# Block of gated scan attention and 8-expert MoE: attention's steps in another order, output product two steps behind, early routing of 24 tiles

## The chip, the core and the metric

One core of a Trainium2 chip. The metric is the device time of one execution in microseconds, the lower the better. Inputs and output lie in HBM; weights and tokens are float32.

## The reference

Four sequences of 1,024 tokens, width 256. A conditioning vector gives shifts, scales and gates (`sa, ca, ga, sb, cb, gb`) for each sequence.

```python
h = layernorm(x) * (1 + ca) + sa
q, v, gate = h @ Wq.T, h @ Wv.T, silu(h @ Wg.T)
state = scan over tokens: state = lam * state + v
y = layernorm(q * state) * ln_gamma + ln_beta
x = x + ga * ((y * gate) @ Wo.T)
h = layernorm(x) * (1 + cb) + sb
probs = softmax(h @ router + bg); top 2 of 8 experts, gates made to sum to 1
each expert takes its first 1229 (token, choice) pairs, all first choices before all second choices
x = x + gb * sum over choices of gate * (gelu(h @ W1[e] + b1[e]) @ W2[e] + b2[e])
```

## The kernel before

**Products.** A float32 operand is split in a high part (`hhi`, `zghi`, `W1hi`) and the rest (`hlo`, `zglo`, `W1lo`), both in float32's fast matmul format, and `product` adds three matmuls for each pair of operands. ScalarE makes the high parts, VectorE or GpSimd the rest.

**Attention.** The 4,096 tokens are 32 tiles of 128, worked in 16 groups g of two tiles (`GROUPS` = 16). Each engine runs the same `sweep` over steps s = -2 to 18, its own `step(s, r)` written out by hand; in one step it works on several groups at once. Semaphores alone tie the engines, and each engine takes its instructions in order. A group goes this way: statistics of x (`stats`, VectorE, step g-2), their reciprocal root (`rstd`, GpSimd: `ve`, `nm`, `rs`, `nr`), `xn` (ScalarE), transpose into bank BX (TensorE, `turn`), modulation `h32` and `hhi` (ScalarE), `hlo` (VectorE), the V, Q and G projections (`project`, 12 matmuls each), the scan into `state`, `ysb` = Q * state, its transpose, statistics of y, `yn`, its transpose, `z`, the gated `zg`, `zghi`, `zglo`, the output product (bank BO), `x1` = X + product with its statistics, then `h2_rows` (normalize, times, plus), transpose, `h2T`, the router's logits and `LG`. The roots of x(s+2) and y(s) are one set of instructions on GpSimd (`rstd` "xy"). In steps 0 to 3 GpSimd also scales Wo for one sequence (`scale_wo`: `wos`, then, behind ScalarE's `wohi`, `wolo`).

In before, a step on VectorE is: scan(s), `zg`(s-1), `ysb`(s), LG(s-3), x statistics (s+2), `zglo`(s-1), y statistics (s), `hlo`(s+1), `x1`(s-1) with statistics. On TensorE: V(s), transpose of yn(s-1), Q(s), logits(s-3), transpose of y(s), of xn(s+1), G(s), output product(s-1), transpose of h2(s-2). On ScalarE: `z`(s-1), `xn`(s+1), `zghi`(s-1), `h32` and `hhi`(s+1), gate(s), `yn`(s), `h2T`(s-2). SyncE loads X and weights and stores GB rows, x1 and h2 of each group in order.

**Tables.** `select` picks the first and second expert of a range of tiles. Then the counts over all 64 (choice, tile) columns (two matmuls), running sums, each pair's place (`pos`), the one-hot matrices of 8 sets of 8 columns (`ohlo`, `oheq`, `ohcp`), and 64 small matmuls that add them up to the table of slots; out of it come the gather table `gidx` and the scatter table `sidx`. `spin(n)` is n matmuls on unused data beside the waits.

**Experts.** Each of the 8 experts takes ten tiles of gathered rows in chunks of 4, 3 and 3 tiles: transpose (`rows`), high and low part (`rows_hi`, `rows_lo`), 8 blocks of W1 with gelu on ScalarE and the split on VectorE, then W2, the gates, and a scatter with addition. Between chunks ScalarE and VectorE split the next expert's W1 and W2, which SyncE loads; it issues the loads of expert 1 after it has seen all gathers of expert 0.

Of the kernel before, what the change touches and what calls it, by code (L numbers as in the profile page):

```python
# [28 lines left out]
def adaln_block(nc, x, attn_wT, ln_gamma, ln_beta, beta_ch, router_w, router_b, w1, b1, w2, b2, cT, wmod, out):  # L29
# [28 lines left out]
    TA = TILES - 3 * TG  # L58
# [16 lines left out]
    with keep:  # L75
# [14 lines left out]
        NC = E * ET  # L90
        xg0 = sb("xg0", [P, ET, DR])
# [4 lines left out]
        JC = 8  # L96
        iob = sb("iob", [P, P, JC], BF16, srt)
        tabc, tabv, tabe, tabo, tabg, tabs = (sb(n, [P, NC], F32, srt)
# [80 lines left out]
        nrs = {"xy": two("nr_xy", [P, 2, TG])}  # L179
# [24 lines left out]
        csum = sb("csum", [P, J + 1, E], F32, sr)  # L204
        posa = sb("posa", [P, J, E], F32, sr)
        posb = sb("posb", [P, J, E], F32, sr)
        pos = sb("pos", [P, J], F32, sr)
        e10 = sb("e10", [P, J], F32, sr)
        past = sb("past", [P, J], F32, sr)
        colb = sb("colb", [P, J], F32, sr)  # L210
        posi = sb("posi", [P, J], I32, sr)
        hii = sb("hii", [P, J], I32, sr)
        hif = sb("hif", [P, J], F32, sr)
        lof = sb("lof", [P, J], BF16, sr)
        col = sb("col", [P, J], BF16, sr)
# [15 lines left out]
        for halves, name in ((W2hi, "W2hi1"), (W2lo, "W2lo1")):  # L231
# [4 lines left out]
        gcur = [sb(f"gcur{o}", [P, ET], I32, sf) for o in range(2)]  # L236
        scur = sb("scur", [P, ET], I32, sf)
# [78 lines left out]

        def at(o, c, a=0, b=None):

            first = (((0, 4, 0), (3, 0, 4))[o][c]) * P
            return slice(first + a, first + (CHUNKS[c][2] if b is None else b))  # L320

# [10 lines left out]
        def sweep(eng, step):  # L332

            for s in range(-2, 4):
                step(s, s % 2)
            with eng.Fori(2, GROUPS // 2 - 1) as i:
                step(2 * i, 0)
                step(2 * i + 1, 1)  # L340
            for s in range(GROUPS - 2, GROUPS + 3):
                step(s, s % 2)
# [4 lines left out]
        def stats(eng, n, g, r, src):  # L347
# [6 lines left out]
            if n == "h":  # L354
                need(eng, s_rs["h"], 3 * (g - 1))
            else:
                need(eng, s_rs["xy"], scaled_x(g - 2) if n == "x" else scaled_y(g - 2))
# [12 lines left out]
        def rstd(eng, n, r, kinds, done):  # L370
# [6 lines left out]
            if n == "xy":  # L377
                eng.wait_ge(s_rs[n], done + 3)
                eng.tensor_tensor(nrs[n][r][:, kinds], nm, rs, ALU.mult).then_inc(s_rs[n], 1)

        def h2_rows(eng, g, q):

            eng.wait_ge(s_rs["h"], 3 * g + 3)
            hold(eng)
            for t in range(TG):
                eng.tensor_scalar(xn2[q][:, t, :], x1[q][:, t, :], of(nms, "h", q)[:, t:t + 1],
                                   of(rss, "h", q)[:, t:t + 1], ALU.add, ALU.mult).then_inc(s_xn2, 1)
# [22 lines left out]
        def _(sp):  # L410
# [57 lines left out]
            for c, (_, n, _) in enumerate(CHUNKS):  # L468
                sp.wait_ge(s_gat[0][c], 16 * n)
# [19 lines left out]
        def _(pool):  # L489
# [48 lines left out]
            def split_first(i):  # L538

                if i < KD:  # L540
                    pool.wait_ge(s_w1, 16)
                    pool.wait_ge(s_w1hi, i + 1)
                    pool.tensor_tensor(W1lo[:, i, :], W1raw[:, i, :], f32(W1hi[:, i, :]), ALU.subtract)\
                        .then_inc(s_w1lo, 1)
                else:
                    i -= KD
                    h = slice(i * KF // 2, (i + 1) * KF // 2)
                    pool.wait_ge(s_w2, 16)
                    pool.wait_ge(s_w2hi, (i + 1) * WP // 2)
                    pool.tensor_tensor(W2lo[0][:, h, :], W2raw[:, h, :], f32(W2hi[0][:, h, :]), ALU.subtract)\  # L550
                        .then_inc(s_w2lo, WP // 2)

            def step(s, r):
                g, q = s - 2, r
                if has(g):
                    need(pool, s_h2, TG * (g - 1))
                    pool.wait_ge(s_mv["h"], TG * g + TG)
                    hold(pool)
                    rstd(pool, "h", q, slice(0, 1), 3 * g)
                    if not (isinstance(g, int) and g == GROUPS - 1):  # L560
                        h2_rows(pool, g, q)

# [17 lines left out]
            pool.wait_ge(s_h2, TG * GROUPS)  # L580
            for i in range(4):
                split_first(i)
# [9 lines left out]
            for n in range(0, J // JC, 2):  # L592
# [27 lines left out]
            def scatter(e, c):  # L620
                t0, n, _ = CHUNKS[c]
                if isinstance(e, int) and e == 0:
                    pool.wait_ge(s_idx, 1)
# [783 lines left out]
```

## Time and profile before

| | us |
|---|---|
| median of 3 runs | 668.2 (668.0 to 672.2) |
| profiled execution | 666.3 |
| its span | 664.6 |
| TensorE busy | 595.9 (90%) |
| VectorE busy | 459.2 (69%) |
| GpSimd busy | 395.2 (59%) |
| ScalarE busy | 270.8 (41%) |

The span runs from the first instruction to the last; the execution has 1.7 us around it. Busy shares are means over stages with different limits, so a stage is read from its own stretch. All other numbers of this text come from the profiled execution, with times counted from the start of its span.

### The profile page before, as it was taken

The page shows a single profiled execution, that of the slowest core. Times are in us where ns is not written, and L with a number is a line of the kernel's source. Part 1 is how long each engine was busy: PE and PEld are TensorE (multiplying, and loading weights), DVE is VectorE, ACT ScalarE, POOL GpSimd, SP SyncE. Part 2 cuts the span into 40 slices and gives each one's busy share as a digit, 9 for nine tenths or more (in the row PEclk, how much of TensorE's full clock was granted, in tenths as well). Part 3 has the DMA queues.
Part 4 walks back from the last instruction along what each step waited for, and adds up shares of the span by engine and source line. Part 5 has one row for each costly group of instructions (what it writes and reads, how often), then busy time and mean ns, then how long its engine had stood idle before and what let it go on. Part 6 is the DMA issues. An engine that isn't in the chain of part 4 may idle for free.

```text
span 664.6 us, 12419 instructions
## 1 busy us (share of the span) xinstructions
PE 595.9 (90%) x4086; PEld 552.6 (83%) x4086; DVE 459.2 (69%) x1059; ACT 270.8 (41%) x481; POOL 395.2 (59%) x462
## 2 busy tenths in 40 slices
PE   4877788888847978999999999999999999999994
PEld 2666788888845556998998998998998998999994
DVE  2775777777776814777877767987668877677653
ACT  4356565665541403543443423443415243433210
POOL 5278877877858447066565557666566754562223
PEclk9899999999976677999999999999999999999997
DMA  7469122122220127247347347557348455332213
GB/s 256 148 205 331 49 95 83 59 95 73 71 95 18 3 72 239 86 78 208 74 65 209 63 74 217 112 87 215 72 70 227 81 145 141 73 60 47 24 22 37
DMA packets 54298, 72.66 MB, mean 109 GB/s; under 512 B 9048, under 2 KB 45788, under 8 KB 53984
## 3 DMA queue, kind: packets, MB, share of 16 engines
q0 software_dynamic: 17488, 31.16, 24.4%
q1 hardware_dynamic: 35920, 39.16, 17.9%
q10 hardware_dynamic: 832, 1.58, 0.7%
q8 instruction: 35, 0.57, 0.4%
q14 instruction: 23, 0.19, 0.1%
HBM read 47.84 MB, written 24.04 MB: 108 GB/s over the span
## 4 chain that ended last, share of the span: by engine, by line
PE 64%; DVE 11%; POOL 9%; issue 9%; ACT 3%; DMA 2%; DVEq 1%; ACTq 0%; POOLq 0%; SPq 0%
PE psum L326 19%; PE psum L328 18%; PE psum L327 18%; PE psum L947 3%; PE psum L962 3%; PE psum L846 2%; POOL rs_xy L376 2%; DVE glo L1325 2%; DMA wraw<-attn_wT 1%; ACT z L692 1%; DVE W1lo L1308 1%; DVE st_y L351 1%; DVE ghi L1323 1%; DVE ysb L1154 1%; ACT yn L733 1%
## 5 line engine op out<-in xcount | busy, mean ns | idle before, releaser
L633 POOL DMA_INDIRECT out<-yb,scur x77 | 123.8, 1608 | 146.2 <-DVE yb L1297 134.5
L775 ACT ACTIVATE g<-psum,b1c 128x512 f32<-128x512 f32 (+2 forms) x168 | 101.7, 613 | 131.2 <-PE psum L328 127.3
L326 PE MATMUL psum<-W2hi,ghi 128*128 128x256 f32 (+1 forms) x536 | 151.9, 283 | 0.9 <-DVE yu L1293 0.9
L328 PE MATMUL psum<-W2hi,glo 128*128 128x256 f32 (+1 forms) x536 | 151.5, 283 | 0.0
L327 PE MATMUL psum<-W2lo,ghi 128*128 128x256 f32 (+1 forms) x536 | 151.2, 282 | 0.0
L326 PE MATMUL psum<-hThi,W1hi 128*128 128x512 f32 (+3 forms) x336 | 119.8, 356 | 2.9 <-issue 2.9
L328 PE MATMUL psum<-hThi,W1lo 128*128 128x512 f32 (+3 forms) x336 | 117.4, 349 | 0.0
L327 PE MATMUL psum<-hTlo,W1hi 128*128 128x512 f32 (+3 forms) x336 | 117.1, 348 | 0.0
L615 POOL DMA_INDIRECT xg<-token_rows,gcur x80 | 91.5, 1144 | 40.0 <-POOL gcur L608 21.8
L1325 DVE TENSOR_TENSOR glo<-g,ghi 128x512 fp32r<-128x512 f32 (+2 forms) x168 | 100.6, 599 | 5.8
L326 PEld LDWEIGHTS psum<-W2hi,ghi 128*128 128x128 f32 (+1 forms) x536 | 101.1, 189 | 1.8 <-DVE yu L1293 1.6
L327 PEld LDWEIGHTS psum<-W2lo,ghi 128*128 128x128 f32 (+1 forms) x536 | 101.3, 189 | 0.2
L328 PEld LDWEIGHTS psum<-W2hi,glo 128*128 128x128 f32 (+1 forms) x536 | 101.0, 188 | 0.0
L1323 DVE CAST ghi<-g 128x512 fp32r<-128x512 f32 (+2 forms) x168 | 66.2, 394 | 32.3 <-ACT g L775 30.5
L1293 DVE TENSOR_TENSOR yu<-psum,b2r 128x256 f32<-128x256 f32 x80 | 33.7, 422 | 69.4 <-PE psum L328 62.8
L326 PEld LDWEIGHTS psum<-hThi,W1hi 128*128 128x128 f32 x336 | 64.0, 190 | 8.3 <-issue 3.3
L328 PEld LDWEIGHTS psum<-hThi,W1lo 128*128 128x128 f32 x336 | 63.8, 190 | 5.3
L327 PEld LDWEIGHTS psum<-hTlo,W1hi 128*128 128x128 f32 x336 | 64.0, 191 | 4.7
L766 ACT ACTIVATE hThi<-psum 128x512 fp32r<-128x512 f32 (+2 forms) x48 | 22.0, 512 | 100.2 <-PE psum L962 76.8
L326 PE MATMUL psum<-hhi,whi 128*128 128x256 f32 x192 | 58.6, 305 | 2.2 <-issue 2.2
L327 PE MATMUL psum<-hlo,whi 128*128 128x256 f32 x192 | 54.7, 285 | 0.0
L328 PE MATMUL psum<-hhi,wlo 128*128 128x256 f32 x192 | 54.7, 285 | 0.0
(176 smaller groups left out, 1066.9 us busy)
## 6 DMA issues: line engine op xcount, KB each, us to landing
W1raw<-w SPq DMA_DIRECT2D x8, 1024.0 KB, 4.9
W2raw<-w SPq DMA_DIRECT2D x8, 1024.0 KB, 9.7
X<-x SPq DMA_DIRECT2D x16, 256.0 KB, 3.3
token_rows<-GB SPq DMA_DIRECT2D x16, 256.0 KB, 2.8
out<-x SPq DMA_DIRECT2D x16, 256.0 KB, 2.2
token_rows<-h SPq DMA_DIRECT2D x16, 256.0 KB, 2.6
out<-zeros SPq DMA_DIRECT2D x1, 1280.0 KB, 7.5
xg<-token_rows,gcur POOLq DMA_INDIRECT x80, 3.8
```

The source lines that it names most:

```text
L326: eng.matmul(dst, lh, rh, start=(i == 0), stop=False)
L327: eng.matmul(dst, lh, rl, start=False, stop=False)
L328: mm = eng.matmul(dst, ll, rh, start=False, stop=(i == n - 1))
L615: pool.indirect_dma_start(out=xg[o][:, t, :], out_offset=None, in_=rows_dram, in_offset=bass.IndirectOffsetOnAxis(ap=gcur[o][:, t:t + 1].b ...
L633: pool.indirect_dma_start(out=out, out_offset=bass.IndirectOffsetOnAxis(ap=scur[:, t:t + 1].bitcast(U32), axis=0), in_=yb[:, t, :], in_off ...
L766: act.activation(hThi[:, k, at(o, c)], psum[:, 6 + k, 0:n], ACT.Copy).then_inc(s_thi, 1)
L775: act.activation(g32[m % NG][:, 0:n], psum[:, m % 4, 0:n], ACT.Gelu_apprx_tanh, bias=b1c[:, e, m:m + 1]).then_inc(s_gelu, 1)
L947: mm = pe.matmul(psum[:, 2, 0:2 * NC], ohlo[:, n, :, j], ohcp[:, n, :, :, j].rearrange("p a c -> p (a c)"), start=(n == 0 and j == 0), sto ...
L962: tr = pe.transpose(psum[:, 6 + k, i * P:(i + 1) * P], xg[o][:, t0 + i, k * P:(k + 1) * P], ident[:])
L1293: v.tensor_tensor(u[0:M, :], psum[0:M, 4 + (TILES_BEFORE[c] + i) % 2, 0:D], b2r[0:M, e, :], ALU.add).then_inc(s_yu, 1)
L1323: v.tensor_copy(ghi[:, m, at(o, c)], g32[m % NG][:, 0:n]).then_inc(s_ghi, 1)
L1325: v.tensor_tensor(glo[:, m, at(o, c)], g32[m % NG][:, 0:n], f32(ghi[:, m, at(o, c)]), ALU.subtract)\
```

## The change

Attention: each engine's step has a new order, and the tail of a group comes a step later. VectorE: scan(s), `x1`(s-2) with statistics, `ysb`(s), `hlo`(s+1), `zg`(s-1), x statistics (s+2), y statistics (s), `zglo`(s-1), LG(s-4). TensorE: V(s), output product(s-2), transpose of xn(s+1), Q(s), transpose of yn(s-1), G(s), transpose of y(s), of h2(s-3), logits(s-4). ScalarE: `xn`(s+1), `yn`(s-1), `h32`, `hhi`(s+1), `z`(s-1), gate(s), `zghi`(s-1), `h2T`(s-3), `xn2`(s-2). GpSimd: `h2_rows`(s-3), the roots of h (s-2), then of x and y. The sweep has one step more. The normalizing part of `h2_rows` (`xn2`) goes from GpSimd to ScalarE; for the last group `last_rows` on VectorE fuses it. In step 0 `mod_rows(BH, 1)` comes ahead of `ysb`.

Routing: `TA` is 24 tiles (26 before). The first choice of these tiles is selected in step 16, their counts are two matmuls of step 16, and their places come at its end (`positions`). Their three sets of one-hots (`NE` = 3) have buffers of their own; sets 0 and 1 are made ahead of the late counts, set 2 behind the late places, and ScalarE makes both products of them (one and eight instructions). The second choice of these tiles is selected after the sweep. GpSimd's shares of the one-hot products and of W1's and W2's first split go to VectorE.

First expert: the first two tiles of rows have a semaphore of their own; they are transposed, split and multiplied with the first four blocks of W1 ahead of the other two tiles. The copies of the index tables (`gcur`, `scur`) are gone.

```diff
@@ GpSimd step
+                g = s - 3
+                if has(g) and not (isinstance(g, int) and g == GROUPS - 1):
+                    h2_rows(pool, g, q)
+                g = s - 2
                 if has(g):
-                    need(pool, s_h2, TG * (g - 1))
+                    need(pool, s_xn2, TG * (g - 1))
                     pool.wait_ge(s_mv["h"], TG * g + TG)
-                    rstd(pool, "h", q, slice(0, 1), 3 * g)
+                    rstd(pool, "h", r, slice(0, 1), 4 * g)
...
-            for i in range(4):
-                split_first(i)
@@ ScalarE step, the order (before: z, xn, zghi, h32, hhi, gate, yn, h2T, wohi)
+                g = s - 1
+                    act.wait_ge(s_rs["xy"], scaled_y(g))
+                    need(act, s_ynT, g - 1)
+                    for t in range(TG):
+                        act.activation(yn[q][:, t, :], bank(BY)[:, t, :], ACT.Identity,
+                                       bias=of(nrs, "y", q)[:, t:t + 1],
+                                       scale=of(rss, "y", q)[:, t:t + 1]).then_inc(s_yn, 1)
...
+                g = s - 2
+                if has(g) and not (isinstance(g, int) and g == GROUPS - 1):
+                    act.wait_ge(s_rs["h"], 4 * g + 4)
+                    need(act, s_h2, TG * (g - 1))
+                    hold(act)
+                    for t in range(TG):
+                        act.activation(xn2[r][:, t, :], x1[r][:, t, :], ACT.Identity,
+                                       bias=of(nrs, "h", r)[:, t:t + 1],
+                                       scale=of(rss, "h", r)[:, t:t + 1]).then_inc(s_xn2, 1)
@@ TensorE step, ahead of Q
+                g = s + 1
+                if has(g):
+                    pe.wait_ge(s_xn, TG * (g + 1))
+                    need(pe, s_h32, KD * g)
+                    need(pe, s_lgs, g - 5)
+                    turn(bank(BX), xn[q], q).then_inc(s_xT, 1)
+                g = s
+                if has(g):
+                    need(pe, s_y, g)
+                    project(0, g, r, s_q, bank(BQ))
+                g = s - 1
+                if has(g):
+                    pe.wait_ge(s_yn, TG * (g + 1))
+                    need(pe, s_z, KD * g)
+                    turn(bank(BN), yn[q], q).then_inc(s_ynT, 1)
+                if isinstance(s, int) and s == GROUPS:
+                    pe.wait_ge(s_ohd, 1)
...
+                    first = OH[:, 0:TA, :].rearrange("p j e -> p (j e)")
+                    pe.matmul(psum[:, BV, 0:TA * E], before[:], first, start=True, stop=True).then_inc(s_cnt0, 1)
+                    pe.matmul(psum[:, BV, TA * E:2 * TA * E], onesb[:], first, start=True, stop=True).then_inc(s_cnt0, 1)
@@ TensorE, tables
             pe.wait_ge(s_w1hi, 1)
-            spin(10)
+            spin(4)
+            slots(0)
             pe.wait_ge(s_ohd, 4)
...
+            pe.matmul(psum[:, BX, 0:JL * E], before[:], late, start=True, stop=True).then_inc(s_cnt, 1)
+            pe.matmul(psum[:, BY, 0:JL * E], onesb[:], late, start=True, stop=True).then_inc(s_cnt, 1)
+            for n in range(1, NE):
+                slots(n)
+            spin(8)
+            for n in range(NE, J // JC):
+                mm = slots(n)
             mm.then_inc(s_slots, 1)
             spin(24)
@@ VectorE step
+                if isinstance(s, int) and s == 0:
+                    mod_rows(BH, 1)
                 g = s
                 if has(g):
                     v.wait_ge(s_q, g + 1)
...
                 g = s - 1
                 if has(g):
+                    v.wait_ge(s_z, KD * (g + 1))
+                    v.wait_ge(s_gate, g + 1)
+                    need(v, s_zghi, g - 1)
+                    v.tensor_tensor(zg[q][:], z[q][:], gate[q][:], ALU.mult).then_inc(s_zg, 1)
+                g = s + 2
+                if has(g) and not (isinstance(s, int) and s == -1):
+                    x_stats(g, r)
+                g = s
+                if has(g):
+                    v.wait_ge(s_yT, g + 1)
+                    stats(v, "y", g, r, [bank(BY)[:, t, :] for t in range(TG)])
@@ VectorE, tables
+            select(slice(0, TA), 1)
+            v.wait_ge(s_iob, 1)
+            onehot(0)
             for k in range(TOPK):
                 select(slice(TA, TILES), k)
...
+            onehot(1)
             v.wait_ge(s_cnt, 2)
...
+            positions(TA, JL, by_tile(psum[:, BX, 0:JL * E], JL), by_tile(psum[:, BY, 0:JL * E], JL), late_pos, late_of)
+            for n in range(2, J // JC):
+                onehot(n)
@@ TensorE, first expert, chunk 0
+                if q == 0:
+                    pe.wait_ge(s_thif, KD)
+                    pe.wait_ge(s_tlof, KD)
+                    for m in range(2):
+                        columns(psum[:, m, :], slice(m * P, (m + 1) * P), 0, FIRST * P, None)
+                    rows(e, o, c)
+                    for m in range(2, 4):
+                        columns(psum[:, m, :], slice(m * P, (m + 1) * P), 0, FIRST * P, None)
+                    pe.wait_ge(s_thi, KD)
+                    pe.wait_ge(s_tlo, KD)
+                    for m in range(4):
+                        columns(psum[:, m, :], slice(m * P, (m + 1) * P), FIRST * P, n, s_w1ps)
+                    rows(e, o, c + 1)
+                    hidden(full, range(KF // 2, KF))
```

## Rows read from the trace of the kernel before

**Rows 1.** Page part 2, TensorE's clock by fortieths; windows: length, busy, clock, DMA share, GB/s
```profile
PEclk9899999999976677999999999999999999999997
...
115.00:125.00 10.00, 8.75 (x74) 8.43 (x73) 7.80 (x21) 6.17 (x12) 7.80 (x14) 1.00 0.23 78
```

**Rows 2.** Timeline of GpSimd, 20 to 190 us: start, duration, instruction, count
```profile
24.61 1.04 POOL L376 TENSOR_TENSOR rs_xy<-ve_xy,neghalf 128x4 f32<-128x4 f32 x1
...
26.15 1.41 POOL L533 TENSOR_TENSOR wos<-wraw,MB 128x256 f32<-128x256 f32 x2
...
74.02 1.04 POOL L376 TENSOR_TENSOR rs_xy<-ve_xy,neghalf 128x4 f32<-128x4 f32 x1
...
164.52 1.04 POOL L376 TENSOR_TENSOR rs_xy<-ve_xy,neghalf 128x4 f32<-128x4 f32 x1
...
183.65 0.71 POOL L376 TENSOR_TENSOR rs_xy<-ve_xy,neghalf 128x2 f32<-128x2 f32 x1
```

**Rows 3.** Timeline of all engines over one step; in brackets idle before, releaser
```profile
111.76 0.76 DVE L351 BATCH_NORM_STATS2 st_y<-psum 128x6 f32<-128x256 f32 x2
...
112.25 0.63 ACT L722 ACTIVATE hhi<-h 128x512 fp32r<-128x512 f32 x1
...
113.22 0.55 POOL L373 TENSOR_SCALAR ve_xy<-mv_xy 128x4 f32<-128x4 f32 x1
...
115.52 1.02 ACT L733 ACTIVATE yn<-psum,nr_xy,rs_xy 128x256 f32<-128x256 f32 x2 [2.14 <-POOL nr_xy L379]
...
116.59 0.66 PE L846 MATMUL psum<-ident,yn 128*128 128x128 f32 x4 [0.95 <-ACT yn L733]
...
117.29 1.02 ACT L692 ACTIVATE z<-psum,bcol,gcol 128x256 f32<-128x256 f32 x2 [0.26 <-PE psum L846]
...
118.34 0.78 DVE L1148 TENSOR_TENSOR zg<-z,gate 128x512 f32<-128x512 f32 x1 [0.66 <-ACT z L692]
...
118.53 0.96 PE L885 MATMUL psum<-rw,h2T 128*128 128x8 f32 x8
...
119.05 0.68 DVE L1154 TENSOR_TENSOR ysb<-psum,state 128x512 f32<-128x512 f32 x1
...
120.05 0.76 DVE L351 BATCH_NORM_STATS2 st_x<-X 128x6 f32 x2 [0.24 <-issue]
...
121.22 0.66 DVE L1169 TENSOR_TENSOR zglo<-zg,zghi 128x512 fp32r<-128x512 f32 x1
```

**Rows 4.** Timeline of TensorE and of VectorE, step 0
```profile
19.65 1.88 PE L834 MATMUL psum<-wm,sct 128*4 128x512 f32 x4
...
23.39 0.38 DVE L1063 COPY modraw<-psum 4x256 f32<-4x256 f32 x1
```

**Rows 5.** Timeline of TensorE, two gaps
```profile
26.22 0.55 PE L326 MATMUL psum<-hhi,whi 128*128 128x256 f32 x1 [2.24 <-issue]
...
48.30 0.66 PE L846 MATMUL psum<-ident,h 128*128 128x128 f32 x4 [2.01 <-POOL h L399]
```

**Rows 6.** Timeline of VectorE and, last, of TensorE, the tables
```profile
203.12 0.18 DVE L1158 TENSOR_TENSOR LG<-psum,rb 128x16 f32<-128x16 f32 x1 [3.68 <-PE psum L885]
...
204.19 2.31 DVE L1111 TENSOR_TENSOR rt_sc<-rt_eq,erank 128x48 f32<-128x48 f32 x1
...
211.52 1.54 DVE L1219 TENSOR_TENSOR_SCAN csum<-onesj,psum 128x64 f32<-128x64 f32 x8 [0.48 <-PE psum L939]
...
216.59 0.49 DVE L1239 TENSOR_TENSOR oheq<-iob,col 128x640 bf16<-128x640 bf16 x1
...
219.00 18.75 PE L947 MATMUL psum<-ohcp,ohlo 128*128 128x160 bf16 x64 [0.91 <-POOL ohcp L595]
```

**Rows 7.** Timelines of GpSimd, TensorE and ScalarE, the first expert
```profile
244.43 1.00 POOL L615 DMA_INDIRECT xg<-token_rows,gcur  x1 [0.30 <-issue]
...
252.95 0.76 PE L326 MATMUL psum<-hThi,W1hi 128*128 128x512 f32 x1 [2.70 <-issue]
...
269.28 2.19 ACT L790 ACTIVATE W2hi<-W2raw 128x512 fp32r<-128x512 f32 x4 [1.18 <-DMA W2raw<-w]
```

More of the change, by code:

```diff
@@ L178, in adaln_block @@
         rss = {n: two(f"rs_{n}", [P, len(n), TG]) for n in ("xy", "h")}
-        nrs = {"xy": two("nr_xy", [P, 2, TG])}
+        nrs = {n: two(f"nr_{n}", [P, len(n), TG]) for n in ("xy", "h")}
         def of(tiles, n, r):
@@ L332, in sweep @@
         def sweep(eng, step):
-            for s in range(-2, 4):
+            for s in range(-2, 6):
                 step(s, s % 2)
-            with eng.Fori(2, GROUPS // 2 - 1) as i:
+            with eng.Fori(3, GROUPS // 2 - 1) as i:
                 step(2 * i, 0)
                 step(2 * i + 1, 1)
-            for s in range(GROUPS - 2, GROUPS + 3):
+            for s in range(GROUPS - 2, GROUPS + 4):
                 step(s, s % 2)
@@ L376, in rstd @@
             eng.tensor_tensor(rs, ve, neghalf[:, kinds], ALU.pow).then_inc(s_rs[n], 1)
-            if n == "xy":
-                eng.wait_ge(s_rs[n], done + 3)
-                eng.tensor_tensor(nrs[n][r][:, kinds], nm, rs, ALU.mult).then_inc(s_rs[n], 1)
+            eng.wait_ge(s_rs[n], done + 3)
+            eng.tensor_tensor(nrs[n][r][:, kinds], nm, rs, ALU.mult).then_inc(s_rs[n], 1)
         def h2_rows(eng, g, q):
[L383 to L387, printed above, removed]
             if isinstance(g, int) and g == 0:
@@ L923, in step @@
                     need(pe, s_h2Ts, g)
-                    turn(bank(BH), h2[r], r).then_inc(s_h2T, 1)
+                    turn(bank(BH), h2[q], q).then_inc(s_h2T, 1)
+                g = s - 4
+                if has(g):
+                    pe.wait_ge(s_h2Ts, g + 1)
+                    need(pe, s_lgs, g)
+                    pe.wait_ge(s_h32, KD * (min(g + 6, GROUPS) if isinstance(g, int) else g + 6))
+                    for t in range(TG):
+                        for k in range(KD):
+                            mm = pe.matmul(psum[:, BX, t * E:(t + 1) * E], h2T[r][:, k, t * P:(t + 1) * P], rw[:, k, :],
+                                           start=(k == 0), stop=(k == KD - 1))
+                    mm.then_inc(s_lg, 1)
             sweep(pe, step)
@@ L964, in rows, with first_rows @@
                 tr.then_inc(s_tr, 1)
+            def first_rows():
+                pe.wait_ge(s_first, 16 * FIRST)
+                for k in range(KD):
+                    for i in range(FIRST):
+                        tr = pe.transpose(psum[:, 6 + k, i * P:(i + 1) * P], xg[0][:, i, k * P:(k + 1) * P], ident[:])
+                tr.then_inc(s_trf, 1)
             def up(e, o, c, held):
@@ L1353, in expert @@
                         outputs(e, o, 1)
+            for i in range(2):
+                h = slice(i * KF // 2, (i + 1) * KF // 2)
+                v.wait_ge(s_w2hi, (i + 1) * WP // 2)
+                v.tensor_tensor(W2lo[0][:, h, :], W2raw[:, h, :], f32(W2hi[0][:, h, :]), ALU.subtract)\
+                    .then_inc(s_w2lo, WP // 2)
             v.wait_ge(s_idx, 1)
```

454 lines of the change are left out of this document (232 added, 222 removed).

## The prediction, made before the changed kernel ran

> **What bounds the kernel now.** I read the windows first. Three stretches add up to the span: attention to about 190 us, the building of the index tables to about 250 us, the experts to the end. In the experts TensorE is busy nearly all the time, and the change leaves their matmuls alone. So look at the first two. In the attention loop TensorE is busy 8.75 us of 10, VectorE and GpSimd 7.8 each [rows 1]: no engine is full, so the length of a step is set by a ring of waits. The cadence is in GpSimd's reciprocal roots: step 0 at 24.61, step 4 at 74.02, step 13 at 164.52, step 15 at 183.65 [rows 2]. That is 12.35 us a step while Wo is being scaled (four steps), then 90.50/9 = 10.06.
>
> The ring is read in the timeline by following one chain from `st_y` until `st_y` comes again [rows 3]. `st_y` to `ve_xy` 1.46 (VectorE's aggregate, then GpSimd finishing an h2 row); to `yn` on ScalarE 2.30; to yn's transpose 1.07; to `z` 0.70; to `zg` 1.05; to `ysb`, which stands behind `zg`, 0.71; to `st_x` 1.00 (the logits' add and the queue); to `zglo` 1.17; to the next `st_y` about 0.58. Sum 10.04, which is the cadence.
>
> **The loop after, step by step.** In the new order `ysb` no longer stands behind `zg`. That would cut the ring, but two other orders close it again. On TensorE the transpose of xn(s+1) now stands ahead of Q(s), and the transpose of yn(s-1) behind Q(s). And xn(s+1) takes its root from the same GpSimd instruction as y(s-1), which waits for `st_y`(s-1). On VectorE `zg`(s-1) and the x statistics stand ahead of `st_y`(s). So the new ring is: `st_y`, root, xn, xT, Q, ynT, z, `zg`, `st_x`, `st_y`. From the same rows:
> - `st_y` to the root's start 1.42. GpSimd is free by then: xn2 has left it, and its step is some 7.5 us.
> - The root to ScalarE 2.25 (2.30 in the rows).
> - xn and the hand-over 1.07 (yn's price; two instructions of one width).
> - xT and Q 1.94: in the rows ynT and Q, equally large, fill 116.59 to 118.53.
> - ynT to `z` 0.70. ScalarE's own arm is no later: yn, two h32, `hhi` at about 0.9, 1.06 and 0.54 behind xn's 0.98 make 3.5, TensorE's arm 3.7.
> - `z` to `zg` 1.05. `zg` to `st_x` 0.65 and 0.3 for the queue. `st_x` to `st_y` 1.17 and about 0.1.
>
> Sum 10.65, against 10.04. What the ring loses (`ysb`, the logits' add, `zglo`, some 1.5 us) is less than what it gains (xT and Q, 1.94, and the queue). I take 10.65 to 10.7; bounds 10.3 and 11. For nine steps that is +5.8 (+2 to +8).
>
> xn2 as two ScalarE activations adds 1.1 us to an engine busy 6.2 of 10, behind everything the ring needs: nothing. The extra root product on GpSimd (0.2) and the deeper output product cost nothing in the loop; x1(s-2) waits for O(s-2), which waits for a `zglo` one step old, and is ready some 3 us before Q. SyncE's stores wait for h2 one step longer; each x1 buffer has two steps to land.
>
> **The first steps.** In step 0 the modulation rows (six small VectorE instructions, 2.1 us from the first [rows 4]) now stand ahead of `ysb`(0), and their product on TensorE, which ended at 21.5, ends at about 21.9. So: 22.0 + 2.1 + `ysb` 0.7 + `hlo` 0.6 + x statistics 1.1 = `st_y`(0) at about 26.4. Before, its root began at 24.61 [rows 2]; now at 28.8: +4.2.
>
> In steps 0 to 3 the copy `wohi` still ends ScalarE's step, but xn and yn, which feed the ring, now stand behind it in the queue: `wos` 1.41 [rows 2] and `wohi` 0.63 [rows 3] enter the ring. 10.65 + 2.04 = 12.7 a step, four times 50.8, against 49.4: +1.4. If GpSimd's old bound had simply gone, it would be four times 10.65, or -6.8; I keep -3 as the bound.
>
> **The clock.** In those steps TensorE has done O and waits for xn: 12.7 less about 8.5 of work, with one gap of 3.4 us, and 6 us in step 1. The rows show a gap of 2.24 us at 24 to 26 us behind which a 256-column matmul takes 0.55 (a whole group of such, with a transpose, passes at 0.12 to 0.15 each in [rows 3]), and one of 2.01 that cost nothing [rows 5]. So I expect the granted clock to fall to 1.2 GHz in step 1 (xT, Q, ynT 2.2 us longer) and for part of the ring in the next three (0 to 1.7 each, I take 0.8): +4.6, bounds 0 and 7. In the later steps the gaps are 0.9 and 1.4; the loop of before had 1.1 and 0.4 and held. The Trainium skill (TensorE: Matmul & The Clock Gate, HAM oscillation) tells of a kernel in which every burst of matmuls was followed by a wait long enough for the next to start at the low clock; that rule speaks against this change, and if it held in every step it would be the third rival below.
>
> **The loop's end.** Steps 14 and 15 have no xn to feed: 10.65 - 1.45 (no `st_x`) = 9.2, then 8.0 (TensorE's own work). 17.2 against 19.13: -1.9.
>
> Attention so far: 4.2 + 1.4 + 4.6 + 5.8 - 1.9 = +14.1.
>
> **The tables.** From the last logits (203.12) to the end of the 64 slot matmuls (219.00 + 18.75) are 34.6 us [rows 6]. After: there is one step more, but from the root of step 15 to the last logits I count 19.9 against 19.5. Then, from the last logits: the second choice of 24 tiles (six instructions, 2.9, an estimate at 0.5 each as `oheq`), which was hidden, and the first one-hots (1.2, two and a half times `oheq`) now stand on the path; the late selection gives back 4 (one product of 48 columns took 2.31, and a second about as much, beside GpSimd's weight splits, which are gone; the small add just before it took 0.18). Set 0 on TensorE waits for ScalarE's nine instructions (about 0.8 for 640 columns, by `hhi`'s 0.63 for 512, and 8 x 0.22 for 80 columns, near the cost of an empty one; estimates), takes 8 x 0.293 = 2.34, and the late counts stand behind it: counts at +9.9. Positions of 40 columns 4.1 (5.1 for 64, from `csum` to `oheq`), set 2's compare and its nine instructions: +17.2; its matmuls +19.5; eight spins of 512 columns at 1.2 GHz, 0.43 each, +22.9; five sets, 11.7: +34.6. The three early sets do leave the tail (7.0 us), but serial waits take their place. A faster ScalarE, or a higher clock behind the spins, gives -3 to -4; I take -1.5, with +2 as the other bound. The Trainium skill (SBUF — State Buffer, Who interferes with whom) says that a VectorE product with both inputs in SBUF is locked out while GpSimd reads SBUF, which fits the 2.31; without it the 4 us would not come back and the sum would be 4 higher.
>
> **The first rows.** The table copy is gone (0.4 ahead of the first gather, 0.8 at each later chunk), two gathers instead of four are awaited (2 x 1.3, the cadence at 244.43 [rows 7]), and transposes and copies are halved: the first product would start some 5.6 us earlier than 252.95. But ScalarE splits the next expert's W2 ahead of the gelu of chunk 1, and at 269.28 it already waited 1.18 for that transfer [rows 7]. SyncE issues it behind the last gather, which comes only 2 us sooner. So TensorE, 5 to 7 us early, meets an empty gelu queue and idles; the gain shrinks to 2, less what the idle clock costs. I take -0.5, bounds -6 and +1. The gather and scatter index copies elsewhere hide beside the matmuls: nothing.
>
> **Sum.** 14.1 - 1.5 - 0.5 = +12.1. The profiled execution took 666.3 us (span 664.6), so 678.4; the median of the runs, 668.2, stands 1.9 higher: 680.
>
> **Rivals.** (1) The early parts pay: no clock loss (-4.6), tables -2.5 more, first rows -5: 668. For it: nothing forbids a faster W2 transfer, and 2 us gaps did no harm. Against it: the 1.18 wait. (2) Faster: the ring is broken, because the root of `st_y` comes early enough that xT never makes Q wait, and VectorE's own work, about 8.9 us a step, decides. It does so once `st_y` to xn is under some 3 us, where the rows give 4.7. Nine steps x -1.15 = -10, and -6.8 in the Wo steps, against +4.2: with the tables as summed, some 656. (3) The clock falls in the loop too: the products of the ring (3 us a step) at the low clock in a third of the steps is about +1 a step: 691. (4) The change doesn't do what it says in the tables: all sets still wait for the late counts. Then TensorE does 18.75 us behind them, +5: 686, inside the forecast's own range.
>
> **Numbers.** Forecast (own range 675 to 688, with rival 4) 0.55; rival 1, 0.18; rival 2, 0.10; rival 3, 0.17. Within 1% (6.7 us) is about what a measurement tells from no change. Faster 0.10 (rival 2); same 0.19 (rival 1); slower 0.71. The range leaves out rival 2 and the tail of rival 3: 665 to 694.
>
> **What the profile would show.** `rs_xy` 10.6 to 10.7 apart in the loop and 12.7 or more in the first four; TensorE idle ahead of xn's transpose, released by ScalarE's xn; GpSimd idle ahead of `ve_xy`; ScalarE waiting for W2raw some 5 us in the first expert. I am wrong if `rs_xy` comes under 10 us apart, or if the stretch from the last logits to the slots' end is under 30.

## The result, and the profile after

The changed kernel takes 683.1 us (median of four runs, 681.4 to 684.7) against 668.1 for the kernel before on the same chip: ratio 1.022, 95% interval 1.019 to 1.025. It is slower by 15 us where I had said 12 (680). Its profiled execution took 684.7 us with a span of 682.5, which is 17.9 more than before. The trace after is of the slowest of the four executions and the trace before of the fastest, which is why the spans differ by 17.9 us and the medians by 15. The terms below are differences of single traces and carry some scatter: in six traces with the same code for the experts (the changed kernel, e1, e2, e3, e5, e8) the time from the slots' end to the end of the span went from 429.6 to 432.0 us.

I read the trace after with the same cuts as the prediction: the roots on GpSimd, the last logits, the end of the slots, the end of the span. First the page's clock by fortieths and two windows of TensorE in the first steps (columns as in [rows 1]):

```profile
PEclk9878899999985559799999999999999999999997
...
44.00:48.00 4.00, 0.90 (x7) 0.66 (x6) 1.69 (x5) 2.17 (x5) 3.10 (x6) 0.52 1.01 345
48.00:52.00 4.00, 4.00 (x24) 4.00 (x23) 0.81 (x2) 2.37 (x5) 1.27 (x4) 0.62 1.03 373
```

In these 8 us TensorE first has almost nothing to do and then works at a granted clock of about 0.6 of full speed; the timeline of ScalarE and TensorE of the same place tells why:

```profile
45.83 0.63 ACT L735 ACTIVATE wohi<-wos 128x512 fp32r<-128x512 f32 x1 [5.63 <-POOL wos L539]
46.37 1.07 ACT L670 ACTIVATE xn<-X,nr_xy,rs_xy 128x256 f32<-128x256 f32 x2
...
47.49 1.12 PE L857 MATMUL psum<-ident,xn 128*128 128x128 f32 x4 [3.10 <-ACT xn L670]
...
50.97 0.62 PE L857 MATMUL psum<-ident,yn 128*128 128x128 f32 x4
...
60.99 0.92 PE L857 MATMUL psum<-ident,xn 128*128 128x128 f32 x4 [3.10 <-ACT xn L670]
```

`xn` stands behind `wohi` in ScalarE's queue, `wohi` waits for GpSimd's `wos`, and TensorE waits for `xn`: 5.76, 3.10, 3.10 and 3.14 us in the four Wo steps. Behind the wait, transpose and Q take 3.48 us here (47.49 to 50.97). The roots, as in [rows 2]:

```profile
28.86 1.04 POOL L387 TENSOR_TENSOR rs_xy<-ve_xy,neghalf 128x4 f32<-128x4 f32 x1
...
83.58 1.04 POOL L387 TENSOR_TENSOR rs_xy<-ve_xy,neghalf 128x4 f32<-128x4 f32 x1
...
177.42 1.04 POOL L387 TENSOR_TENSOR rs_xy<-ve_xy,neghalf 128x4 f32<-128x4 f32 x1
...
194.51 0.71 POOL L387 TENSOR_TENSOR rs_xy<-ve_xy,neghalf 128x2 f32<-128x2 f32 x1
```

Step 0 at 28.86; four steps of 13.68 (12.35 before); nine of 93.84/9 = 10.43 (10.06 before); the last two 17.09. One step of the loop answers to [rows 3]:

```profile
123.19 0.76 DVE L362 BATCH_NORM_STATS2 st_y<-psum 128x6 f32<-128x256 f32 x2
...
124.56 0.48 POOL L384 TENSOR_SCALAR ve_xy<-mv_xy 128x4 f32<-128x4 f32 x1 [3.14 <-DVE mv_xy L371]
...
126.98 1.09 ACT L670 ACTIVATE xn<-X,nr_xy,rs_xy 128x256 f32 x2 [2.55 <-POOL nr_xy L389]
...
128.13 0.66 PE L857 MATMUL psum<-ident,xn 128*128 128x128 f32 x4 [1.28 <-ACT xn L670]
...
130.04 0.60 PE L857 MATMUL psum<-ident,yn 128*128 128x128 f32 x4
...
130.69 1.02 ACT L703 ACTIVATE z<-psum,bcol,gcol 128x256 f32<-128x256 f32 x2
...
131.74 0.69 DVE L1298 TENSOR_TENSOR zg<-z,gate 128x512 f32<-128x512 f32 x1 [0.20 <-ACT z L703]
...
132.35 0.75 DVE L362 BATCH_NORM_STATS2 st_x<-X 128x6 f32 x2
...
133.52 0.76 DVE L362 BATCH_NORM_STATS2 st_y<-psum 128x6 f32<-128x256 f32 x2
```

It is the ring of the prediction, link by link: 1.37 to the root's start, 2.42 to `xn`, 1.15 to its transpose, 1.91 for transpose and Q, 0.65, 1.05, 0.61, 1.17. Both idle times that I had named are there: GpSimd's ahead of `ve_xy` (3.14) and TensorE's ahead of the transpose (1.28). Then the tables, as in [rows 6]:

```profile
214.99 0.17 DVE L1314 TENSOR_TENSOR LG<-psum,rb 128x16 f32<-128x16 f32 x1 [1.99 <-PE psum L940]
...
218.66 3.03 ACT L750 ACTIVATE early_ohcp<-early_oheq 128x80 bf16<-128x80 bf16 x8
...
221.84 2.48 PE L961 MATMUL psum<-early_ohcp,early_ohlo 128*128 128x160 bf16 x8 [4.98 <-ACT early_ohcp L750]
...
230.62 3.03 ACT L750 ACTIVATE early_ohcp<-early_oheq 128x80 bf16<-128x80 bf16 x8
...
233.80 2.48 PE L961 MATMUL psum<-early_ohcp,early_ohlo 128*128 128x160 bf16 x8 [4.27 <-DVE late_oheq L1223]
...
239.16 11.80 PE L961 MATMUL psum<-late_ohcp,late_ohlo 128*128 128x160 bf16 x40
```

35.97 us from the last logits to the end of the slots (250.96), 34.63 before: TensorE waits for ScalarE's eight small products of each early set. At 233.80 the row names `late_oheq`, which set 2 doesn't use; the products of set 2 on ScalarE ended at 233.65 (230.62 + 3.03). And the first expert, which answers to [rows 7]:

```profile
261.01 0.36 PE L337 MATMUL psum<-hThi,W1hi 128*128 128x256 f32 x1 [1.46 <-DVE hTlo L1379]
...
271.69 0.41 SPq L483 DMA_DIRECT2D W2raw<-w  x1
...
285.08 2.19 ACT L802 ACTIVATE W2hi<-W2raw 128x512 fp32r<-128x512 f32 x4 [10.51 <-DMA W2raw<-w]
...
287.79 0.69 PE L337 MATMUL psum<-hThi,W1hi 128*128 128x384 f32 x1 [9.21 <-ACT g L787]
```

The first product starts 10.05 us behind the slots' end (15.2 before), but ScalarE stands 10.51 us before `W2raw`, TensorE 9.21 before ScalarE, and the granted clock behind that gap is 0.50 from 288 to 292 and 0.83 from 292 to 296. From the slots' end to the end of the span: 431.5 us, 426.8 before.

The 17.9 us of span, by these cuts: start +4.25, Wo steps +5.31, loop +3.34, last two steps -2.04, to the last logits +1.0, tables +1.34, experts +4.7.

### The profile page after: what moved, and what is told of

It is laid out like the page before. It is cut to its first block, busy times and chain, and to the rows that moved or that the text cites. A ratio compares the mean times of both kernels' runs of the same rounds, so it can differ in the third digit from the quotient of the medians.

```text
span 682.5 us, 12387 instructions
## 1 busy us (share of the span) xinstructions
PE 594.2 (87%) x4090; PEld 552.6 (81%) x4090; DVE 453.9 (66%) x1083; ACT 294.0 (43%) x537; POOL 337.6 (49%) x393
## 4 chain that ended last, share of the span: by engine, by line
PE 51%; DVE 5%; DMA 3%; issue 1%; ACT 1%; POOL 0%; ACTq 0%; DVEq 0%; SPq 0%
PE psum L337 17%; PE psum L339 16%; PE psum L338 16%; PE psum L990 2%; DMA W2raw<-w 2%; DVE glo L1439 2%; DVE W1lo L1422 1%; DVE ghi L1437 1%; DMA xg<-token_rows,gidx 1%; DVE yu L1407 0%; ACT hThi L778 0%; POOL xg L594 0%; DVE hTlo L1389 0%; ACT W2hi L802 0%; DVE gs L1401 0%
## 5 line engine op out<-in xcount | busy, mean ns | idle before, releaser
L611 POOL DMA_INDIRECT out<-yb,sidx x77 | 122.2, 1587 | 184.6 <-DVE yb L1411 126.4
L337 PE MATMUL psum<-hThi,W1hi 128*128 128x384 f32 (+3 forms) x344 | 121.5, 353 | 10.9 <-ACT g L787 9.2
L339 PE MATMUL psum<-hThi,W1lo 128*128 128x384 f32 (+3 forms) x344 | 118.8, 345 | 0.0
L338 PE MATMUL psum<-hTlo,W1hi 128*128 128x384 f32 (+3 forms) x344 | 118.6, 345 | 0.0
L594 POOL DMA_INDIRECT xg<-token_rows,gidx x80 | 92.5, 1157 | 47.6 <-issue 47.0
L337 PEld LDWEIGHTS psum<-hThi,W1hi 128*128 128x128 f32 x344 | 65.7, 191 | 15.8 <-ACT g L787 9.4
L339 PEld LDWEIGHTS psum<-hThi,W1lo 128*128 128x128 f32 x344 | 65.6, 191 | 4.8
L338 PEld LDWEIGHTS psum<-hTlo,W1hi 128*128 128x128 f32 x344 | 65.8, 191 | 4.2
L337 PE MATMUL psum<-hhi,whi 128*128 128x256 f32 x192 | 60.0, 312 | 0.0
L778 ACT ACTIVATE hThi<-psum 128x384 fp32r<-128x384 f32 (+2 forms) x46 | 20.9, 508 | 81.9 <-PE psum L990 58.5
```

Of the source, the lines that this page charges most:

```text
L337: eng.matmul(dst, lh, rh, start=(i == 0), stop=False)
L338: eng.matmul(dst, lh, rl, start=False, stop=False)
L339: mm = eng.matmul(dst, ll, rh, start=False, stop=(i == n - 1))
L594: pool.indirect_dma_start(out=xg[o][:, t, :], out_offset=None, in_=rows_dram, in_offset=bass.IndirectOffsetOnAxis(ap=gidx[:, e, t:t + 1].b ...
L611: pool.indirect_dma_start(out=out, out_offset=bass.IndirectOffsetOnAxis(ap=sidx[:, e, t:t + 1].bitcast(U32), axis=0), in_=yb[:, t, :], in_ ...
L778: act.activation(hThi[:, k, at(o, c)], psum[:, 6 + k, 0:n], ACT.Copy).then_inc(s_thi, 1)
```

## Experiments

Times are medians against the kernel before on the same chip (667.1 to 667.7 there). All but e6 are edits of the changed kernel; "after the slots" is the time from the end of the 64 slot matmuls to the end of the span.

**e1: xn's root freed from st_y.** x's statistics and root go one step further ahead.

```
-                if has(s + 2):
-                    need(pool, s_xn, TG * (s + 1))
-                    pool.wait_ge(s_mv["x"], TG * (s + 3))
+                if has(s + 3):
+                    need(pool, s_xn, TG * (s + 2))
+                    pool.wait_ge(s_mv["x"], TG * (s + 4))
```

> The changed kernel with the x statistics and their root made one step further ahead (x(s+3) shares the root instruction with y(s)); the loop is one pair of steps shorter and those two steps are written out. Theory (the loop is set by the ring st_y, root, xn, xT, Q, ynT, z, zg, st_x, st_y, which xn closes): xn no longer waits for st_y, the ring falls to about 8.7 and VectorE's own work, 8.9 to 9.1, decides: rs_xy 8.9 to 9.3 apart in the loop (10.43 now), 10.7 to 11.5 in the first four steps (13.5 to 14.3 now), the granted clock full there; total 658 to 664. Rival (an engine's queue or its work sets the step, not xn's wait): rs_xy stays at 10.2 or more, total 679 to 684.

Measured: 669.9 us, ratio to before 1.002 (1.000 to 1.004). The roots in its loop on GpSimd:

```profile
112.20 1.04 POOL L387 TENSOR_TENSOR rs_xy<-ve_xy,neghalf 128x4 f32<-128x4 f32 x1
121.56 1.04 POOL L387 TENSOR_TENSOR rs_xy<-ve_xy,neghalf 128x4 f32<-128x4 f32 x1
130.63 1.04 POOL L387 TENSOR_TENSOR rs_xy<-ve_xy,neghalf 128x4 f32<-128x4 f32 x1
```

9.2 a step (the root of step 0 comes 1.9 us later, at 30.75, and is carried along): the wait of `xn` for `st_y` was 1.2 us of each loop step, and the ring of the prediction is shown for the loop. In the first four steps my expectation fell: 13.2 to 13.8, nearly as before the edit. `xn` has its root early there, but ScalarE's queue holds it behind `wohi`, which waits 5.19 us for `wos`:

```profile
47.23 0.63 ACT L735 ACTIVATE wohi<-wos 128x512 fp32r<-128x512 f32 x1 [5.19 <-POOL wos L539]
47.76 1.08 ACT L670 ACTIVATE xn<-X,nr_xy,rs_xy 128x256 f32<-128x256 f32 x2
```

**e2: wohi out of the ring.** In ScalarE's step, behind `xn`(s+1) and `yn`(s-1); the old place, at the end of step s, is gone:

```
+                if isinstance(s, int) and 1 <= s <= B:
+                    act.wait_ge(s_wo, 3 * (s - 1) + 2)
+                    act.activation(wohi[:, s - 1], wos[:], ACT.Copy).then_inc(s_wohi, 1)
```

> The changed kernel with the copy wohi(s-1) made in ScalarE's step s behind xn and yn, in place of at the end of step s-1. Theory (wohi and the wait for wos stand in the ring ahead of xn, and the TensorE gap of 3.1 to 5.8 us that this makes is what lowers the clock): rs_xy of steps 0 to 4 come 10.5 to 11 apart, clock full: 11 us less, total 671 to 674. Rival 1 (GpSimd's scaling of Wo sets these steps, as in the kernel before): 12.3 apart, 4.5 us less, 678 to 679. Rival 2 (the low clock does not hang on the gap): 11.8 to 12.2 apart, total 676 to 678 with the granted clock still low.

Measured: 676.3 us, ratio 1.013 (1.010 to 1.016). Steps of 12.17, 12.17, 11.39 and 11.41 where they were 14.26, 13.50, 13.48 and 13.48: 7.6 us less over the four, between my theory and its rivals. In the first two steps what is left above 10.65 is the low clock (0.57 at 32 to 36 us, 0.50 at 44 to 48): from `xn`'s transpose to `yn`'s TensorE takes 3.42 and 3.47 us, where the loop has 1.91. ScalarE waits 4.4 us for `xn`'s root in the second. In the last two steps this stretch takes 1.91, and what holds their last 0.7 us is open.

**e5: both.** The edits of e1 and e2.

> The edits of e1 and e2 together. In e1 the loop fell to 9.2 a step but the first four stayed at 13.4, since there xn, although its root is early, stands in ScalarE's queue behind wohi, which waits for wos and so for y's root. Theory (both queue places make the ring of the first steps): with both gone rs_xy of steps 0 to 4 come 9.5 to 10.8 apart and the granted clock stays high, 11 to 14 us less than e1: total 655 to 659. Rival (in these steps GpSimd, with wos, wolo and the roots, or the low clock sets the step whatever the order): 11.2 to 12.2 apart as in e2, total 662 to 665.

Measured: 659.4 us, ratio 0.989 (0.987 to 0.990), 1.1% under the kernel before. The four steps take 9.82, 9.82, 10.80 and 10.80. TensorE's windows:

```profile
36.00:40.00 4.00, 1.65 (x12) 1.48 (x12) 3.43 (x11) 2.95 (x6) 0.00 (x0) 1.00 0.46 150
40.00:44.00 4.00, 3.55 (x31) 3.58 (x32) 3.25 (x8) 1.45 (x3) 3.25 (x6) 1.00 0.57 178
44.00:48.00 4.00, 3.61 (x32) 3.40 (x30) 2.66 (x7) 3.70 (x9) 3.06 (x5) 1.00 0.75 231
```

The clock (third figure from the right) is full here, where the like places of the changed kernel had 0.52 and 0.62; one window, 60 to 64 us, still has 0.57. Each edit frees `xn` from one of two holds that are in series, a root and a queue place. In the first four steps either alone leaves the other; together they take 13.5 us out, e1 alone 0.9 and e2 alone 7.6 (roots of steps 0 to 4).

**e3: the modulation rows back.** VectorE's `mod_rows(BH, 1)` behind `st_y`(0), as before.

> The changed kernel with VectorE's second half of the modulation rows put back behind ysb(0), the statistics and st_y(0), as in the kernel before. Theory (the six small instructions on VectorE delay st_y(0), and the loop's chain keeps every us of it): rs_xy(0) at 24.6 to 25.0 (28.86 now), total 4.0 to 4.5 less, 678.5 to 679.5. Rival (something of the rows is needed soon after, so that the time is lost in step 0 or 1): rs_xy(0) earlier but rs_xy(4) less than 2 us earlier, total 681 to 683.

Measured: 680.9 us, ratio 1.019 (1.018 to 1.021): 2.2 less, about half of what was expected. The root of step 0 comes at 27.20. `ysb`(0) is made at 20.90, 3.6 us sooner, but its transpose on TensorE starts only at 24.12:

```profile
20.79 1.88 PE L845 MATMUL psum<-wm,sct 128*4 128x512 f32 x4
...
24.12 0.60 PE L857 MATMUL psum<-ident,ysb 128*128 128x128 f32 x4
```

In between TensorE has the row product and G(0). In the kernel before, the transpose stood directly behind the row product, with G behind it, and ran at 21.46. The row product itself starts at another time in each trace (19.65 before, 20.95 in e6, whose attention is the same; 20.45, 20.05 and 19.78 in the changed kernel, e4 and e7), so I count from there to the root: 4.96 us before and 4.95 in e6, 8.41 in the changed kernel (8.42 in e4 and in e7), 6.41 here. So the change makes 3.45 us: 2.0 are the small VectorE instructions and 1.45 TensorE's order, G ahead of the transpose of y. The remaining 0.8 of the 4.25 is where the row product happened to start.

**e4: the weights loaded earlier.** SyncE no longer waits for the gathers, and VectorE splits the first expert's W2 ahead of its wait for the slots:

```
-            sp.wait_ge(s_first, 16 * FIRST)
-            for c in range(NCH):
-                sp.wait_ge(s_gat[0][c], gathered(0, 0, c))
```

> The changed kernel with SyncE's waits for the first expert's gathers taken out ahead of the loads of expert 1's weights, and VectorE's W2lo of expert 0 made ahead of its wait for the slots, so that the loads start near 240 to 243 in place of 271.7. Theory (the 10.5 us ScalarE wait for W2raw, the 9.2 us idle TensorE and the low clock behind it come of the load standing behind the gathers): no wait for W2raw at W2hi; slots' end to the end of the span 423 to 426 (431.5 now), total 675 to 678. Rival 1 (the loads only take the place of the gathers on the DMA engines): first product later by 2 us or more, total 681 to 685. Rival 2 (ScalarE would have waited for something else at that place anyway): the wait shows another name, total 682 to 684.

Measured: 672.4 us, ratio 1.008 (1.006 to 1.010). The loads are issued at 239.6 and 241.8, before any gather, and W2 lands in 5.5 us. ScalarE goes from one gelu to the copy without a wait:

```profile
273.05 0.69 ACT L784 ACTIVATE g<-psum,b1c 128x512 f32<-128x512 f32 x1 [0.67 <-DVE glo L1442]
273.64 2.18 ACT L799 ACTIVATE W2hi<-W2raw 128x512 fp32r<-128x512 f32 x4
275.72 2.10 ACT L784 ACTIVATE g<-psum,b1c 128x384 f32<-128x384 f32 x4
```

After the slots 419.1: 12.4 less than the changed kernel, more than theory and rivals had it, and 7.7 less than the kernel before. (Against the six traces with the changed kernel's experts it is 10.5 to 12.9.) The early `W2lo` is no part of it: in the changed kernel it ran while VectorE had nothing else to do, and the first product starts 9.67 us behind the slots' end for 10.05.

**e6: the same on the kernel before.** Only SyncE's wait is taken out there.

> The kernel before with one edit: SyncE doesn't wait for the first expert's gathers ahead of the loads of expert 1's weights (GpSimd and ScalarE have split the first expert's by about 217). It tells what e4's 12.4 us are. Slots' end to the end of the span is 426.8 in the kernel before and 419.1 in e4. Theory (the early first rows are worth 5 us by themselves, and only the late W2 hid that): the kernel before gains 1 to 3, to 424 to 426, total 665 to 667. Rival (the loads alone make the difference and the early first rows give nothing): it falls to 419 to 421, total 660 to 662.

Measured: 666.6 us, ratio 0.998 (0.997 to 1.000). After the slots 425.2, 1.6 less, as the theory had it. So the place of the load was worth next to nothing before the change and 12.4 us behind it.

**e7: the second expert's gathers held back** until its W2 has landed.

```
+                if e == 1 and c == 0:
+                    pool.wait_ge(s_w2, 32)
```

> The changed kernel with GpSimd's gathers for expert 1 held until expert 1's W2 has landed. Theory (the load of W1 and W2 takes 13.4 us in place of 10.0 because seven gathers run beside it): W2 lands 7 to 8 us after its issue, ScalarE's wait falls from 10.5 to 4 to 6, total 676 to 679. Rival 1 (the place of the issue, 5 us behind the last gather of expert 0, is what counts, and the gathers cost little): landing still 11 us or more, total 682 to 684. Rival 2 (the held gathers delay scatters and the second expert more than the load gains): total 684 or more.

Measured: 678.8 us, ratio 1.017 (1.016 to 1.019); after the slots 425.5, 6.1 less. W2 lands 8.7 us after its issue in place of 13.4 and ScalarE waits 5.40. So about 5 us of the wait come of the gathers beside the load; the other 5 I put down to the place of the issue. Both figures are rough: without this edit the wait at this place is between 7.4 us (e5) and 11.3 (e3).

**e8: the small products on VectorE**, one instruction of 640 columns for each early set:

```
-                for j in range(JC):
-                    act.activation(ohcp[:, 1, :, j], oheq[:, :, j], ACT.Copy, scale=float(n * JC + j + 1))
+                v.tensor_tensor(ohcp[:, 1], oheq, jp1[:, n * JC:(n + 1) * JC].unsqueeze(1).broadcast_to([P, NC, JC]),
+                                ALU.mult).then_inc(s_ohj, 1)
```

> The changed kernel with the second product of the three early one-hot sets made by VectorE as one instruction each, in place of ScalarE's eight small ones each. Theory (ScalarE's eight, 3.03 us a set, stand on the path of sets 0 and 2, where I had taken 1.8): last LG to the slots' end falls from 36.0 to 33.5 to 34.5, total 681 to 682. Rival (the set's compare on VectorE and the positions of the last 40 columns set it, so the products only move to the busier engine): 36 or more, total 683 to 684.

Measured: 679.2 us, ratio 1.019 (1.016 to 1.022). From the last logits to the slots' end 32.3 us, 3.7 less (I had expected 1.5 to 2.5): the work of 3.03 us on ScalarE is one of 0.48 on VectorE,

```profile
217.90 0.48 DVE L1221 TENSOR_TENSOR early_ohcp<-early_oheq,jp 128x640 bf16<-128x640 bf16 x1
```

**e9 to e12: the edits together.** e9 is e1, e2, e3, e4 and e8.

> The edits of e1, e2, e3, e4 and e8 together on the changed kernel. Theory (they act in different stretches, so their gains add): from e5's 659.4, 1.7 for the rows of modulation, 3.7 for the small products, and slots' end to the end from 429.8 to 419 to 420 with the loads early: total 642 to 645, 3.5% under the kernel before. Rival (a gain in attention or the tables makes an engine late for the next stage, as W2 in the changed kernel): 648 or more.

Measured: 644.8 us, ratio 0.965 (0.963 to 0.968). After the slots 419.1, tables 32.1. The gains add up but for one place: the roots of steps 3 to 5 are 13.32 and 11.19 apart (10.80 and 9.68 in e5), which e12 takes up. The x statistics a step ahead (e1) are no part of the change, and only the early load was also tried on the kernel before (e6), so what e9 owes to the change and what to the edits is open.

e10 undoes the early two tiles in e9: the first chunk of four tiles is awaited, transposed and split whole.

> e9 with the first expert's first chunk as in the kernel before: four tiles gathered, transposed, copied and split whole, no early two tiles. Theory (once the loads are early, the early two tiles are worth the 5 us by which the first product comes sooner): 4 to 6 us more than e9, slots' end to the end 424 to 425 in place of 419 to 420. Rival (ScalarE's and VectorE's queue gives the time back in chunk 0, and nearly all of e4's gain is the loads): within 2 us of e9.

Measured: 651.3 us, ratio 0.977 (0.974 to 0.979), 6.5 more than e9; after the slots 426.3 against 419.1, 7.2 more. With e6 (425.2) this is a second reading of one thing: the early two tiles are worth 6 to 7 us, once W2 is there in time.

e11 moves `zg`(s-1) behind the y statistics in e9.

> e9 with zg(s-1) behind the y statistics on VectorE. Theory (the ring left in e1, st_y, root, yn, ynT, z, zg, st_x, st_y, about 8.7 by the rows, decides the 9.2 of a step): with zg behind st_y it is broken and TensorE's own 8.7 or so decides: 8.7 to 8.9 a step, 3 to 5 us less than e9. Rival 1 (VectorE's own work already sets the 9.2): no change within 1.5 us. Rival 2 (zg later makes zghi and zglo late for O, which stands ahead of xT on TensorE): 9.5 or more, slower than e9.

Measured: 656.9 us, ratio 0.983 (0.981 to 0.985), 12.2 more than e9. Steps of 10.0: the second rival. `zghi` and `zglo` come late, and O, which stands ahead of xn's transpose on TensorE, waits:

```profile
123.38 0.63 ACT L714 ACTIVATE zghi<-zg 128x512 fp32r<-128x512 f32 x1 [2.22 <-DVE zg L1294]
...
124.04 0.69 DVE L1301 TENSOR_TENSOR zglo<-zg,zghi 128x512 fp32r<-128x512 f32 x1 [0.70 <-ACT zghi L714]
...
125.22 0.38 PE L337 MATMUL psum<-wohi,zghi 128*128 x1 [1.51 <-DVE zglo L1301]
```

So what sets the 9.2 of a step in e1 and e9 was not settled by it. In e9's loop TensorE is busy 9.19 of 10 us (8.27 in the changed kernel), which leaves little:

```profile
120.00:130.00 10.00, 8.76 (x74) 8.57 (x75) 8.09 (x23) 7.64 (x15) 7.41 (x15) 1.00 0.23 79
...
sum 30.00, PE 27.55 PEld 26.78 DVE 24.42 ACT 23.35 POOL 22.26; mean PE 9.19 PEld 8.93 DVE 8.14 ACT 7.78 POOL 7.42
```

e12 is e9 with the first expert's weights loaded behind the stores of groups 0 to 3.

> e9 with SyncE's loads of the first expert's W1 and W2 and of b2 moved behind the stores of groups 0 to 3. In e9 the roots of steps 3, 4 and 5 come 13.32 and 11.19 apart where e5 has 10.80 and 9.68, and VectorE idles 5.09 us ahead of its residual sum at 65.4. Theory (the sum waits for the store of an earlier x1, which SyncE issues behind 3 MB of weights, now that step 0 comes earlier and the row broadcast later): the two steps fall to 10.8 and 9.7, 3 to 4 us less than e9, total 640.5 to 642. Rival (something else holds the sum): no change beyond 1.5 us, 643 to 646.

Measured: 644.1 us, ratio 0.965 (0.963 to 0.968), no difference from e9 that the medians can tell, though the span is 1.7 shorter. The step of 13.32 falls to 10.79 and VectorE's wait of 5.09 us ahead of the residual sum is gone, so the stores behind 3 MB of weights were its cause. The step of 11.2 stays. e10, whose attention is that of e9, has 9.64 there; its granted clock from 72 to 76 us is 0.95, where e9 has 0.51 and e12 0.76. That points at the clock, but no run tests it.

## Why the prediction was right, and where it was wrong

The median came within 3.1 us, but not by every step. In the span the terms gave +12.1 and the trace +17.9: attention to step 15 came 3.2 lower (10.9 for 14.1), the stretch from there to the slots' end 3.8 higher (+2.3 for -1.5) and the experts 5.2 higher (+4.7 for -0.5). And I had put the median 1.9 above the profiled execution, where it lies 1.6 below: by luck this halves the miss, which is 6.3 in the profiled execution (684.7 for 678.4).

- **Loop**, forecast +5.8, measured +3.3, inside the bounds (+2 to +8). The ring and its waits were right; e1 shows it by breaking it. The term was too long by 0.22 a step: `zg` to `st_y` took 1.78 where I counted 2.22, as the queue between `zg` and `st_x` cost nothing.
- **First four steps**, forecast +1.4 for `wohi` in the ring and +4.6 for the clock, +6.0; measured +5.3. e2 and e5 show both causes: the queue place, and the clock, which is full in e5 from 32 to 60 us. The rows give the split: from `xn`'s transpose to `yn`'s TensorE took 3.48, 3.48, 3.28 and 3.12 us in the four steps and 1.91 in the loop, so the clock cost 5.7 there, and -0.4 is left for the queue and the rest. Both terms were off, and the misses largely cancel. Behind idle times of 3.10 to 5.76 us the clock fell, while 1.28 us in every loop step left it at 1.00 (100 to 140 us), so rival 3 did not happen. The mechanism is the one that the Trainium skill (TensorE: Matmul & The Clock Gate, HAM oscillation) tells of a kernel whose every burst starts slow; this trace agrees with it for the four Wo steps alone (granted clock 0.50 at 32 to 36 us, 0.66 at 60 to 64).
- **Start**, forecast +4.2, measured +4.25: the number is right by luck. I laid nearly all of it on six VectorE instructions; e3 shows 2.0 for them and 1.45 for TensorE's order, G(0) ahead of y's transpose, which I had not followed. The last 0.8 is scatter: in e6 the root of step 0 comes 1.3 us later than in the kernel before, with the same attention.
- **Last two steps**, forecast -1.9, measured -2.0. From there to the last logits, counted at +0.4 but left out of the sum, measured +1.0.
- **Tables**, forecast -1.5 (bounds -4 and +2), measured +1.3. The selection gave back what I said: its product of 64 columns took 0.23 where one of 48 had taken 2.31 [rows 6], now that GpSimd splits no weights beside it. The step that failed is the price of ScalarE's eight products of 80 columns, which I put at 0.22 each, near the cost of an empty one: they took 0.38, 1.3 us more on the path of set 2, and e8 gives 3.7 us back by taking them away. The 1.5 that I took off the counted 34.6 for a faster ScalarE or clock did not come. The Trainium skill (SBUF — State Buffer, Who interferes with whom) says that a VectorE product of two SBUF inputs is shut out by a GpSimd that reads SBUF; the trace agrees: in the kernel before the same product of 48 columns takes 0.21 us at 209.65, when GpSimd's split of W2 (204.05 to 208.74) is over.
- **First rows**, forecast -0.5, bounds -6 and +1, measured +4.7: the step that failed, outside its bounds (+2.8 with the lowest of the six traces). I had the mechanism (ScalarE early, `W2raw` late, TensorE idle) but wrote that the gain shrinks to 2 "less what the idle clock costs", as though waiting could only give the gain back; the wait for `W2raw`, put at some 5 us, took 10.5. The parts, from the runs: the load in time is worth 1.6 in the kernel before (e6), the early tiles 6.1 more (e4 against e6; 7.2 by e10), and the late load costs 12.4 (e4): 426.8 - 1.6 - 6.1 + 12.4 = 431.5. Three things made the wait more than the head start. W2 landed 13.4 us after its issue where I had kept the old 10.0, so ScalarE began its copy 34.1 us behind the slots' end, 2.6 later than before (31.5). Why the load was slower is open: the kernel before has as many gathers beside it. Behind the copy TensorE had to wait for the gelu of chunk 1 as well. And it restarted at the low clock: 4 us at 0.50 and 4 at 0.83 are 2.7 us of work lost.
- **Rivals.** Rival 1 (668, no clock loss, early parts pay) did not happen; e4 shows that its last part is real when the load comes early (419.1 after the slots for 426.8). Rival 2 (the ring is broken) did not happen; e5 makes that case by another edit and comes to 659, near the 656 that I had given it (its terms add up to about 653). Rival 4 did not happen: set 0 runs at 221.84, and the late counts only at 224.14.

The 15 us, then, come of orders and waits that can be mended one by one: with `xn` freed, `wohi` behind it, the modulation rows back, the load early and the small products in one instruction, the kernel is 3.5% faster than the kernel before (e9). Whether the kernel before would gain as much from such edits without the change was not tried, but for the load.

## What to carry to other kernels

A stage that starts earlier makes its supplier late: cost the transfer from its own release, and count the wait, the refilling of the queues behind it and the low clock, not only the head start that is given back. Where an operand is held twice, by a root and by a queue place, undoing one may show little; try both together before the theory is dropped. When an order is turned, follow each engine's queue down to the first reader, TensorE's too, as in step 0.

## What I had not expected of the hardware

- The load of W1 and W2 ran at 350 to 400 GB/s beside the gathers and then ended in a tail: in the changed kernel the rate falls at about 282 us from some 380 to 20 to 30 GB/s and W2 lands about 3 us later. 24 GB/s for 2.8 us is 67 KB, about one sixteenth of the 1 MB; e1 and e2 have the same tail, the kernel before (10.0 us) has none. That one of the 16 DMA engines is behind is only argued from these numbers. The gathers of the second expert are not what makes the tail: e7 holds them back and has it too, 22 GB/s for the last 1.7 us. With no gather under way at all (e4) W2 took 5.5 us.
- ScalarE took 0.38 us for 80 columns taken with a stride of eight, and 0.83 for 640 in a row; the same values in one VectorE instruction took 0.48.
